# A two-layer attention and expert block: lookup-table columns packed without padding, one chunk fewer, and the widest select in two pieces at other places

## The chip, the cores and the metric

One Trainium2 chip, all 8 NeuronCores, one launch. Two cores share a sequence: each computes layer 0 for all 512 positions and layer 1's queries for its own 256. The metric is device microseconds of the slowest core.

## The reference, cut to what matters

```
x = L0_attn_x                                   # (4, 512, 256)
xn = layernorm(x)
x = x + attn0(xn) * silu(moe(xn))               # 16 heads; 7 routed experts, top 2, and one shared
xn = layernorm(x)
def ghost_linear(x, idx, lut):
    return einsum('bsh,oh->bso', x, lut[idx])   # lut has 16 entries; idx is int32
gate = ghost_linear(xn, gate_idx, lut)          # gate_idx, up_idx (688, 256)
up = ghost_linear(xn, up_idx, lut)
h = silu(gate) * up
ffn = ghost_linear(h, down_idx, lut)            # down_idx (256, 688)
x = x + attn1(xn) * silu(ffn)                   # attn1: 16 heads, low-rank queries and keys, causal
```

The change concerns `lut[idx]`: the three weight matrices of layer 1's feed-forward have to be made from 16 table entries and integer indices before the last stage.

## The kernel before, in words

The kernel is a row of stages, each with one instruction list per engine and a barrier behind it: `start` (norm, projections), `heads` for layer 0, `experts`, `between` (norm and folded weights of layer 1), `heads` for layer 1, `finish` (layer 1's feed-forward and the output).

Beside these, table chunks are worked off. The weights lie as 128 partitions by 4608 columns: gate and up, each two chunks of 128 input rows by 768 columns (688 padded), and down, six row tiles by 256 columns. They are cut in 16 chunks of 288 columns. Per chunk:
- `lut_prepare` (L273), VectorE: the index as bytes (L278), bit 0 as an integer (L279), then four mask operations on words of four bytes (L285): bits 1, 2 and 3, and last bit 4, which marks padding (index 16) and overwrites the bytes.
- `lut_leaves` (L288), GpSimd: eight leaves, each one of two table entries chosen by bit 0 (L294). In layer 1's heads GpSimd makes four and ScalarE the other four (`lut_leaves_scalar`, L298). Both count up the semaphore `leaves_done`.
- `lut_select` (L307), VectorE: three levels of `copy_predicated` (L317) over four, two and one pairs of leaves: 1152, 576 and 288 columns. It waits first for all eight leaves of the chunk (L310) and all its masks. For the last chunk the 256 padded columns are then set to zero (L321).
- `lut_high` (L324), ScalarE: the result rounded to the high part, and the load of the index two chunks ahead; `lut_low` (L333), GpSimd: the rest as the low part. Every matmul of the last stage is three: high by high, high by low, low by high (`matmul3`, L75).

Chunk 0 is worked in `start`, 1 to 5 in layer 0's heads (pairs 2 to 6), 6 to 8 in `experts`, 9 in `between`, 10 to 15 in layer 1's heads (pairs 1 to 6).

The order of work in `heads` is written out by hand, per engine, in a loop over heads h = 2p + e. A pair's chunk begins at its odd head: masks behind the later levels (L1000), ScalarE's leaves behind the last exponential (L924), GpSimd's leaves at the end of its round (L1056). The next pair's even head has, on VectorE: maxima of the scores, a reciprocal, `turns(p + 1)` (L936, the rotation of the next pair's queries, L944 to L953, and in layer 0 also of its keys), the last maximum, then the first, widest level (L1012). The odd head has its maxima, a reciprocal, the scaled outputs (L980), then the later levels (L998). GpSimd adds the halves of the rotation in layer 0 (L1038) and subtracts for the low part of the outputs (`out_low`, L1042) in both. In `experts` VectorE has the later levels, the masks and the first level at the end of an expert's round (L1311 to L1316).

In `finish` (L1521) six tiles of 128 rows of the inner dimension go through gate and up, silu, product, and down; the last tile has 48 rows of weights and 80 of zeros.

Lines that set this order in `heads`:

```
1001:                 if e == 0 and p + 1 < PAIRS:
1002:                     turns(p + 1)
1003:                 maxes(h, TILES - 1)
1011:                 if e == 0 and p - 1 in chunk_of:
1012:                     lut_select(nc, dve, g, lut, chunk_of[p - 1], FIRST_LEVEL)
```

## Time and profile before

| what | value |
|---|---|
| median of 3 runs | 426.58 us (424.97 to 426.89) |
| the profiled execution's own time | 426.02 us |
| its span, core 2 | 424.2 us; all cores 417.2 to 424.2 |
| busy share of the span | TensorE 83%, VectorE 68%, ScalarE 53%, GpSimd 43% |
| mean granted TensorE clock | 0.874, 0.864, 0.862, 0.865 on cores 0 to 3; 0.918, 0.914, 0.913, 0.934 on cores 4 to 7 |
| one layer-1 pair of heads, steady | 9.69 us, for instance from 362.65 to 372.34 |

The profile is of the slowest core. Times are microseconds from the start of the span. A row of an engine's order of time gives the start, the length, the instruction with its line, what it writes and reads, and in brackets how long the engine had been idle and which instruction released it. PE is TensorE, PEld its weight loads, DVE VectorE, ACT ScalarE, POOL GpSimd. Rows of neighbouring instructions of the same form are merged ("x2"): their length then goes from the start of the first to the end of the last.

### The profile page before, as it was taken

To read this page: it belongs to the slowest core of one execution; us is meant where nothing else is said; L and a number is where in the kernel's file an instruction comes from. 1 tells how busy PE (TensorE), PEld (TensorE's weight loads), DVE (VectorE), ACT (ScalarE), POOL (GpSimd) and SP (SyncE) were. 2 spreads that over 40 slices of the span, in tenths; PEclk is the share of its full clock that TensorE was granted. 3 is DMA by queue.
4 is the path that set the end of the run, shared out by engine and by line. 5 is a ranking of instruction groups with operands and counts; after the bars stand their busy time and mean duration, and the time that the engine had idled before them with its cause. 6 is when DMAs were issued, how large, how long until landed. Compare 5 with 4: busy or idle time off the path is not lost. (4 is left out here: it accounts for less than half of the span.)

```text
span 424.2 us, 5933 instructions; the slowest of 8 cores (417.2 to 424.2 us)
## 1 busy us (share of the span) xinstructions
PE 350.1 (83%) x1772; PEld 252.9 (60%) x1772; DVE 287.7 (68%) x620; ACT 224.0 (53%) x568; POOL 180.9 (43%) x202
## 2 busy tenths in 40 slices
PE   4754696997978988889999999959776997887695
PEld 3633374655645655468778887746554755554495
DVE  2733886589887796211998988759955788887341
ACT  3351355565574566533827364444462778887530
POOL 1604422456967764340979694140300223444200
PEclk9866977999988888888888888767896999998999
DMA  6331100330342110142373827004400011110000
GB/s 181 97 94 45 44 19 15 74 88 3 100 95 94 40 38 4 39 109 93 127 211 121 201 67 193 1 2 152 158 3 0 8 33 27 29 26 14 13 3 25
DMA packets 17128, 28.48 MB, mean 67 GB/s; under 512 B 3172, under 2 KB 9664, under 8 KB 16968
## 3 DMA queue, kind: packets, MB, share of 16 engines
q1 hardware_dynamic: 15080, 26.04, 21.5%
q10 hardware_dynamic: 2016, 2.07, 1.9%
q8 instruction: 14, 0.23, 0.2%
q14 instruction: 18, 0.15, 0.1%
HBM read 27.78 MB, written 0.32 MB: 66 GB/s over the span
## 5 line engine op out<-in xcount | busy, mean ns | idle before, releaser
L294 POOL TENSOR_SCALAR all_lut_leaf<-all_lut_bit,all_lut_steps,all_lut_table 128x288 f32<-128x288 int32 x104 | 67.5, 663 | 57.7 <-DVE all_lut_bits L285 56.7
L886 ACT ACTIVATE hd_probs<-hd_s_ps,hd_negmax 128x128 f32<-128x128 f32 (+2 forms) x96 | 51.7, 544 | 53.2 <-DVE hd_negmax L959 52.7
L959 DVE TENSOR_REDUCE hd_negmax<-hd_s_ps 128x1 f32<-128x128 f32 (+2 forms) x96 | 45.1, 502 | 17.4 <-PE hd_s_ps L814 14.1
L317 DVE COPY_PREDICATED all_lut_leaf<-all_lut_bits,all_lut_leaf 128x1152 f32<-128x1152 uint8 (+2 forms) x48 | 51.6, 1075 | 6.3 <-POOL all_lut_leaf L294 4.4
L830 PE MATMUL hd_t_ps<-all_identity,hd_probs 128*128 128x128 f32 x256 | 43.4, 297 | 13.4 <-ACT hd_probsT L895 12.7
L830 PEld LDWEIGHTS hd_t_ps<-all_identity,hd_probs 128*128 128x128 f32 x256 | 31.3, 151 | 29.0 <-issue 21.6
L336 POOL TENSOR_TENSOR all_lut_weights_lo<-all_lut_leaf,all_lut_weights_hi 128x288 fp32r<-128x288 f32 x16 | 13.2, 823 | 62.3 <-ACT all_lut_weights_hi L328 62.3
L895 ACT ACTIVATE hd_probsT<-hd_t_ps 128x128 f32<-128x128 f32 (+1 forms) x64 | 26.0, 430 | 24.3 <-PE hd_t_ps L830 24.0
L812 PE MATMUL hd_s_ps<-at0i_KE,hd_QE 128*128 128x128 f32 (+3 forms) x64 | 28.7, 565 | 8.6 <-POOL at0i_KO L1038 5.4
L1038 POOL TENSOR_TENSOR hd_QE<-all_gate,hd_RS 64x512 f32<-64x512 f32 x8 | 10.2, 1276 | 43.2 <-DVE hd_RS L947 42.4
L1042 POOL TENSOR_TENSOR head_outputs<-head_outputs_unsplit,head_outputs 128x512 fp32r<-128x512 f32 (+1 forms) x14 | 15.6, 1117 | 21.3 <-ACT head_outputs L901 21.0
L944 DVE TENSOR_TENSOR hd_RS<-hd_fold_ps,at0i_sin 128x512 f32<-128x512 f32 x16 | 11.0, 687 | 19.6 <-PE hd_fold_ps L79 19.6
L1270 DVE SCALAR_TENSOR_TENSOR moe_UL<-moe_up_ps,moe_b_up,moe_UH 128x512 fp32r<-128x512 f32 x16 | 11.2, 740 | 18.9 <-ACT moe_UH L1222 18.9
L812 PE MATMUL hd_s_ps<-at0i_KO,hd_QO 128*128 128x128 f32 (+3 forms) x64 | 23.5, 477 | 0.0
L812 PE MATMUL hd_s_ps<-at_KO,hd_QO 128*128 128x256 f32 (+1 forms) x32 | 14.4, 534 | 10.0 <-ACT hd_probs L886 10.0
L838 PE MATMUL hd_o_ps<-hd_probsT,at0i_V 128*64 128x512 f32 (+3 forms) x128 | 20.9, 473 | 1.4 <-ACT hd_probsT L895 1.4
L812 PEld LDWEIGHTS hd_s_ps<-at0i_KE,hd_QE 128*128 128x128 f32 x64 | 13.5, 252 | 12.2 <-issue 11.0
L886 ACT ACTIVATION_READ_ACCUMULATOR hd_probs<-hd_s_ps,hd_negmax 128x1 f32 x96 | 19.1, 199 | 0.0
L1140 POOL TENSOR_TENSOR moe_lo_up<-at_moe_raw_up,moe_hi_up 128x512 fp32r<-128x512 f32 x8 | 11.2, 1395 | 16.7 <-ACT moe_hi_up L1216 16.7
L838 PEld LDWEIGHTS hd_o_ps<-hd_probsT,at0i_V 128*64 128x64 f32 x128 | 9.0, 146 | 14.0 <-issue 10.8
L812 PE MATMUL hd_s_ps<-at_KE,hd_QE 128*128 128x256 f32 (+1 forms) x32 | 13.8, 514 | 4.2 <-DVE hd_QO L953 2.3
L328 ACT ACTIVATE all_lut_weights_hi<-all_lut_leaf 128x288 fp32r<-128x288 f32 x16 | 7.1, 441 | 18.9 <-DVE all_lut_leaf L317 18.6
(307 smaller groups left out, 1006.0 us busy)
## 6 DMA issues: line engine op xcount, KB each, us to landing
weights_to_fold<-in_fold SPq DMA_DIRECT2D x8, 640.0 KB, 4.6
at0i_stage_fold<-in_fold SPq DMA_DIRECT2D x8, 448.0 KB, 5.1
at_moe_raw_up<-in_w_up SPq DMA_DIRECT2D x8, 256.0 KB, 4.3
at_moe_raw_gate<-in_w_gate SPq DMA_DIRECT2D x8, 256.0 KB, 4.9
at_moe_raw_down<-in_w_down SPq DMA_DIRECT2D x8, 256.0 KB, 4.5
...
```

The costliest lines, as they stand in the source:

```text
L294: nc.gpsimd.tensor_scalar(g["leaf"][:, i, :], g["bit0"][:], g["steps"][:, i:i + 1], g["table"][:, 2 * i:2 * i + 1], ALU.mult, ALU.add).the ...
L317: nc.vector.copy_predicated(at[:, :, 0, :], mask, at[:, :, gap, :]).then_inc(lut.level_done, 1)
L336: nc.gpsimd.tensor_tensor(g["LL"][:, cols], g["leaf"][:, 0, :], plain(g["LH"][:, cols]), ALU.subtract).then_inc(lut.lo, 1)
L812: nc.tensor.matmul(out, q[:, p % 2, i * P:(i + 1) * P], kk[:, p % st.kbuf, 0:SEES[i] * P], start=True, stop=False)
L830: mm = nc.tensor.transpose(t_ps[i % 2][:, j * P:(j + 1) * P], PR[:, h % BACK, starts[i] + j, :], ident[:])
L838: mm = nc.tensor.matmul(o_ps[e * LAT:(e + 1) * LAT, FIRST[j] * P:NQ], st.V[:, j, :], PT[:, e, j, FIRST[j] * P:NQ], start=j == 0, stop=j == ...
L886: nc.scalar.activation(PR[:, h % BACK, starts[i]:starts[i + 1], :], score(h, i).rearrange("p (j n) -> p j n", j=SEES[i]), ACT.Exp, bias=NM ...
L895: nc.scalar.activation(PT[:, h % 2, 0:SEES[i], i * P:(i + 1) * P], t_ps[i % 2][:, 0:SEES[i] * P].rearrange("p (j n) -> p j n", j=SEES[i]), ...
L959: nc.vector.tensor_reduce(NM[:, h % BACK, i:i + 1], score(h, i), AX.X, ALU.max, negate=True).then_inc(s.max_done, 1)
L1042: nc.gpsimd.tensor_tensor(st.outs.lo[:, p, :], scaled(p), plain(st.outs.hi[:, p, :]), ALU.subtract).then_inc(s.o_lo, 1)
L1140: nc.gpsimd.tensor_tensor(lo[n][:, e % 2], raw[n][:, e % 2], plain(hi[n][:, e % 2]), ALU.subtract).then_inc(w_lo[n], 1)
L1270: ins = V.scalar_tensor_tensor(out=UL[:, e % 2, m, :], in0=ups[e % 2][:, m, :], scalar=b_up[:, e, m:m + 1], in1=plain(UH[:, e % 2, m, :]), ...
```

## The change

The columns of gate and up are packed, 688 instead of 768 each, so that 4288 columns are used and 15 chunks of 288 hold them. The chunk in `between` is gone, with its prepare, leaves, select, high and low part; layer 1's heads have chunks 9 to 14. The padding bit, the zeroing and the tile `zero` are gone; the last inner tile has 48 rows everywhere in `finish`. The widest level is two instructions of two pairs each. In layer 0's heads both come between the turn of the queries and that of the keys (pairs 3 to 6; in pair 7 at the old place). In layer 1's heads the first half comes ahead of the turn of the queries and the second at the old place (pairs 2 to 6; in pair 7 both at the old place).

```
-LUT_COLS = 2 * DC * INTER_PAD + IT * D
-LUT_CHUNKS = 16
-LUT_CHUNK = LUT_COLS // LUT_CHUNKS
+LUT_CHUNKS = 15
+LUT_CHUNK = 288
+LUT_COLS = LUT_CHUNKS * LUT_CHUNK
+LUT_PREPARED = 5
+SELECTS = ((1, slice(0, 2)), (1, slice(2, 4)), (2, slice(0, 2)), (3, slice(0, 1)))
+FIRST_HALF, SECOND_HALF, FIRST_LEVEL, LATER_LEVELS, ALL_LEVELS = range(0, 1), range(1, 2), range(0, 2), range(2, 4), range(0, 4)
-LUT_START, LUT_HEADS0, LUT_EXPERTS, LUT_BETWEEN, LUT_HEADS1 = 0, range(1, 6), range(6, 9), 9, range(10, 16)
+LUT_START, LUT_HEADS0, LUT_EXPERTS, LUT_HEADS1 = 0, range(1, 6), range(6, 9), range(9, 15)
...
@@ lut_prepare
-    for bit in (1, 2, 3, 0):
-        if bit == 0:
-            dve.wait_ge(lut.bits_done, 6 * chunk + 5)
-        every = sum((1 << bit if bit else LUT) << (8 * i) for i in range(WORD))
+    for bit in range(1, LUT_BITS):
+        every = sum((1 << bit) << (8 * i) for i in range(WORD))
...
@@ lut_select
     dve.wait_ge(lut.leaves_done, LUT_HALF * (chunk + 1))
-    dve.wait_ge(lut.bits_done, 6 * (chunk + 1))
-    for level in levels:
+    dve.wait_ge(lut.bits_done, LUT_PREPARED * (chunk + 1))
+    for step in steps:
+        level, part = SELECTS[step]
         pairs, gap = LUT_HALF >> level, 1 << (level - 1)
         at = leaf[:].rearrange("p (n two) c -> p n two c", n=pairs)
-        mask = bits[:, level, :].unsqueeze(1).to_broadcast([P, pairs, LUT_CHUNK])
-        wait(dve, lut.level_done, 3 * chunk + level - 1)
-        nc.vector.copy_predicated(at[:, :, 0, :], mask, at[:, :, gap, :]).then_inc(lut.level_done, 1)
-    if chunk == LUT_CHUNKS - 1 and LUT_BITS - 1 in levels:
-        dve.wait_ge(lut.level_done, 3 * LUT_CHUNKS)
-        nc.vector.copy_predicated(leaf[:, 0, LUT_CHUNK - D:], bits[:, 0, LUT_CHUNK - D:], g["zero"][:].to_broadcast([P, D])).then_inc(lut.zeroed, 1)
+        mask = bits[:, level, :].unsqueeze(1).to_broadcast([P, part.stop - part.start, LUT_CHUNK])
+        wait(dve, lut.level_done, count * chunk + (step if level > 1 else 0))
+        nc.vector.copy_predicated(at[:, part, 0, :], mask, at[:, part, gap, :]).then_inc(lut.level_done, 1)
...
@@ heads, VectorE
             def turns(p):
+                if layer == 1 and p - 2 in chunk_of:
+                    lut_select(nc, dve, g, lut, chunk_of[p - 2], FIRST_HALF)
                 for i, kind in enumerate(KINDS_ROPED):
+                    if kind == "key" and p - 2 in chunk_of:
+                        lut_select(nc, dve, g, lut, chunk_of[p - 2], FIRST_LEVEL)
...
                 if e == 0 and p - 1 in chunk_of:
-                    lut_select(nc, dve, g, lut, chunk_of[p - 1], FIRST_LEVEL)
+                    placed = () if p + 1 == PAIRS else (FIRST_LEVEL if layer == 0 else FIRST_HALF)
+                    if len(placed) < len(FIRST_LEVEL):
+                        lut_select(nc, dve, g, lut, chunk_of[p - 1], FIRST_LEVEL[len(placed):])
...
@@ between
-            lut_high(nc, act, a, g, lut, LUT_BETWEEN)
...
-            lut_prepare(nc, dve, g, lut, LUT_BETWEEN)
...
-            lut_select(nc, dve, g, lut, LUT_BETWEEN)
...
-            lut_leaves(nc, pool, g, lut, LUT_BETWEEN)
-            lut_low(nc, pool, g, lut, LUT_BETWEEN)
-            pool.wait_ge(lut.lo, LUT_BETWEEN + 1)
...
@@ finish
-    starts = (0, DC * INTER_PAD, 2 * DC * INTER_PAD)
+    starts = (0, DC * INTER, 2 * DC * INTER)
+    rows = lambda m: min(P, INTER - m * P)
...
-                        mm = matmul3(nc, gu_ps[m % 3][:, which, :], LH[:, cols], LL[:, cols], XH[:, c, :], XL[:, c, :],
+                        mm = matmul3(nc, gu_ps[m % 3][0:rows(m), which, :], LH[:, cols], LL[:, cols], XH[:, c, :], XL[:, c, :],
...
-                    mm = matmul3(nc, d_ps[m][:], LH[:, cols], LL[:, cols], HH[:, c, :], HL[:, c, :], c == 0, c == IT - 1)
+                    k = slice(0, rows(c))
+                    mm = matmul3(nc, d_ps[m][:], LH[k, cols], LL[k, cols], HH[k, c, :], HL[k, c, :], c == 0, c == IT - 1)
```

ScalarE's and VectorE's instructions of `finish` are cut to `rows(m)` partitions in the same way, and the index array is laid out to match.

## Rows read from the trace of the kernel before

**Rows 1.** Engines by stage (window, length, busy us and count per engine, PEclk, DMA share, GB/s): layer-0 heads, experts, last stage.
```profile
28.00:181.00 153.00, 127.65 (x619) 80.31 (x617) 107.11 (x252) 82.14 (x248) 80.33 (x84) 0.85 0.20 54
181.00:280.00 99.00, 93.09 (x344) 74.79 (x344) 71.29 (x97) 47.05 (x79) 57.75 (x51) 0.80 0.42 120
400.50:424.20 23.70, 18.66 (x156) 18.42 (x156) 6.05 (x16) 6.19 (x15) 0.00 (x0) 0.99 0.04 12
```

**Rows 2.** DVE in order of time, one layer-1 pair (start us, length us, instruction, idle before).
```profile
362.65 1.33 DVE L317 COPY_PREDICATED all_lut_leaf<-all_lut_bits,all_lut_leaf 128x576 f32<-128x576 uint8 x2
364.30 1.12 DVE L285 TENSOR_SCALAR all_lut_bits<-all_lut_bits 128x72 int32<-128x72 int32 x4
...
366.86 0.17 DVE L966 RECIPROCAL hd_inv_sums<-hd_sums 128x2 f32<-128x2 f32 x1 [0.52 <-ACT hd_probs L886]
366.94 0.42 DVE L944 TENSOR_TENSOR hd_RS<-hd_pj_ps,loaded_ahead 128x256 f32<-128x256 f32 x1
...
368.95 0.68 DVE L959 TENSOR_REDUCE hd_negmax<-hd_s_ps 128x1 f32<-128x512 f32 x1
369.55 1.43 DVE L317 COPY_PREDICATED all_lut_leaf<-all_lut_bits,all_lut_leaf 128x1152 f32<-128x1152 uint8 x1
371.05 0.42 DVE L959 TENSOR_REDUCE hd_negmax<-hd_s_ps 128x1 f32<-128x256 f32 x1
371.92 0.17 DVE L966 RECIPROCAL hd_inv_sums<-hd_sums 128x2 f32<-128x2 f32 x1 [0.44 <-ACT hd_probs L886]
```

**Rows 3.** DVE, the fourth mask operation of that pair, alone.
```profile
364.74 0.68 DVE L285 TENSOR_SCALAR all_lut_bits<-all_lut_bits 128x72 int32<-128x72 int32 x1
```

**Rows 4.** DVE by form, layer-1 heads: a 128x576 copy_predicated.
```profile
L317 DVE COPY_PREDICATED all_lut_leaf<-all_lut_bits,all_lut_leaf 128x576 f32<-128x576 uint8 x6 | 4.8, 798 | 0.0
```

**Rows 5.** ACT in order of time, the same layer-1 pair.
```profile
366.73 2.17 ACT L303 ACTIVATE all_lut_leaf<-all_lut_bit,all_lut_table,all_lut_steps 128x288 f32<-128x288 int32 x4
371.10 0.70 ACT L886 ACTIVATE hd_probs<-hd_s_ps,hd_negmax 128x512 f32<-128x512 f32 x1
```

**Rows 6.** POOL in order of time, the same layer-1 pair.
```profile
370.54 1.00 POOL L1042 TENSOR_TENSOR head_outputs<-head_outputs_unsplit,head_outputs 128x256 fp32r<-128x256 f32 x1 [2.70 <-ACT head_outputs L901]
```

**Rows 7.** DVE in order of time, two layer-0 pairs: key turn and wide select.
```profile
111.87 0.69 DVE L944 TENSOR_TENSOR hd_RS<-hd_fold_ps,at0i_sin 128x512 f32<-128x512 f32 x1 [1.80 <-PE hd_fold_ps L79]
...
114.30 2.50 DVE L317 COPY_PREDICATED all_lut_leaf<-all_lut_bits,all_lut_leaf 128x1152 f32<-128x1152 uint8 x1
...
130.05 0.69 DVE L944 TENSOR_TENSOR hd_RS<-hd_fold_ps,at0i_sin 128x512 f32<-128x512 f32 x1 [2.34 <-PE hd_fold_ps L79]
...
132.48 2.15 DVE L317 COPY_PREDICATED all_lut_leaf<-all_lut_bits,all_lut_leaf 128x1152 f32<-128x1152 uint8 x1
```

**Rows 8.** POOL in order of time, the leaves and the query add behind them, same pairs.
```profile
106.70 4.52 POOL L294 TENSOR_SCALAR all_lut_leaf<-all_lut_bit,all_lut_steps,all_lut_table 128x288 f32<-128x288 int32 x8 [0.20 <-DVE all_lut_bits L285]
...
123.82 4.52 POOL L294 TENSOR_SCALAR all_lut_leaf<-all_lut_bit,all_lut_steps,all_lut_table 128x288 f32<-128x288 int32 x8 [0.20 <-POOL all_lut_weights_lo L336]
128.60 1.28 POOL L1038 TENSOR_TENSOR hd_QE<-all_gate,hd_RS 64x512 f32<-64x512 f32 x1 [0.26 <-POOL all_lut_leaf L294]
```

**Rows 9.** Who waited for whom from 78 to 160 us (total us, times, longest).
```profile
PE hd_t_ps L830 <- ACT hd_probsT L895: 8.1, 5, 2.7
```

**Rows 10.** DVE in the experts stage: a wide select, then two operations against POOL.
```profile
230.23 2.56 DVE L317 COPY_PREDICATED all_lut_leaf<-all_lut_bits,all_lut_leaf 128x1152 f32<-128x1152 uint8 x1 [0.97 <-POOL all_lut_leaf L294]
...
233.98 3.41 DVE L1294 TENSOR_TENSOR moe_G<-moe_UP,all_gate 128x512 f32<-128x512 f32 x2
```

**Rows 11.** POOL at the same place in the experts stage.
```profile
231.41 2.48 POOL L1140 TENSOR_TENSOR moe_lo_gate<-at_moe_raw_gate,moe_hi_gate 128x512 fp32r<-128x512 f32 x1
...
235.10 1.74 POOL L1140 TENSOR_TENSOR moe_lo_up<-at_moe_raw_up,moe_hi_up 128x512 fp32r<-128x512 f32 x1
```

**Rows 12.** DVE between the layers: the normalise behind the select.
```profile
292.04 1.29 DVE L445 TENSOR_TENSOR all_gate<-all_gate,be_rstd 128x512 f32<-128x512 f32 x2 [0.37 <-ACT be_rstd L464]
```

**Rows 13.** DVE, last pair of layer 1: the zeroing.
```profile
393.01 0.50 DVE L321 COPY_PREDICATED_SCALAR all_lut_leaf<-all_lut_bits,all_zero 128x256 f32 x1
```

More of the change, by code:

```diff
@@ L290, in lut_leaves @@
     pool.wait_ge(lut.steps_done, 1)
-    pool.wait_ge(lut.bits_done, 6 * chunk + 2)
+    pool.wait_ge(lut.bits_done, LUT_PREPARED * chunk + 2)
     wait(pool, lut.lo, chunk)
@@ L298, in lut_leaves_scalar @@
 def lut_leaves_scalar(nc, act, g, lut, chunk, leaves):
-    act.wait_ge(lut.bits_done, 6 * chunk + 2)
+    act.wait_ge(lut.bits_done, LUT_PREPARED * chunk + 2)
     wait(act, lut.lo, chunk)
@@ L1538, in up @@
                     for c in range(DC):
-                        cols = slice(starts[which] + c * INTER_PAD + m * P, starts[which] + c * INTER_PAD + (m + 1) * P)
-                        mm = matmul3(nc, gu_ps[m % 3][:, which, :], LH[:, cols], LL[:, cols], XH[:, c, :], XL[:, c, :],
+                        cols = slice(starts[which] + c * INTER + m * P, starts[which] + c * INTER + m * P + rows(m))
+                        mm = matmul3(nc, gu_ps[m % 3][0:rows(m), which, :], LH[:, cols], LL[:, cols], XH[:, c, :], XL[:, c, :],
                                      c == 0, c == DC - 1)
@@ L1563, in high @@
                 act.wait_ge(s.h_done, m + 1)
[L1564 removed]
+                k = slice(0, rows(m))
+                nc.scalar.activation(HH[k, m, :], HF[k, m % 2, :], ACT.Copy).then_inc(s.h_hi, 1)
             nc.scalar.preload_act_table_set(SILU)
@@ L1656, in layouts @@
     f["lane"] = np.arange(EXPERTS, 0, -1, dtype=np.float32)[None]
-    def padded(i, rows, cols):
-        o = np.full((rows, cols), LUT, np.int32)
-        o[:i.shape[0], :i.shape[1]] = i
-        return chunks(o).reshape(P, -1)
-    f["index"] = np.concatenate([padded(d["L1_ffn_gate_idx"].T, D, INTER_PAD), padded(d["L1_ffn_up_idx"].T, D, INTER_PAD),
-                                 padded(d["L1_ffn_down_idx"].T, INTER_PAD, D)], 1)
+    down = np.zeros((INTER_PAD, D), np.int32)
+    down[:INTER] = d["L1_ffn_down_idx"].T
+    f["index"] = np.zeros((P, LUT_COLS), np.int32)
+    f["index"][:, :LUT_USED] = np.concatenate([chunks(i.astype(np.int32)).reshape(P, -1) for i in (
+        d["L1_ffn_gate_idx"].T, d["L1_ffn_up_idx"].T, down)], 1)
     f["index"] = np.ascontiguousarray(f["index"].reshape(P, LUT_CHUNKS, LUT_CHUNK).transpose(1, 0, 2))
```

28 lines of the change are left out of this document (13 added, 15 removed).

## The prediction

> **What bounds the kernel now.** I read the windows by stage first, then each stage's order of time, engine by engine, then the waits. The sum is made against the profiled execution: span 424.2 us, its own time 426.02, 0.56 under the median of the runs. About 0.5% (2.1 us) is what a measurement of this kernel can tell from no change.
>
> In the experts TensorE is busy 93.1 of 99 us and in the last stage the matmuls follow each other at 0.12 us [rows 1], so work taken from other engines there buys nothing. Both head stages leave TensorE idle for a sixth of their time or more, and are bound by loops over several engines.
>
> Layer 1's heads repeat every 9.69 us. From ScalarE's last exponential of a pair it is ScalarE that runs without a gap: four leaves (366.73 to 368.90), query copies, exponentials, until 371.9 [rows 5]. VectorE waits for that end at 371.92 [rows 2]; then it runs without a gap through the later levels, the masks and the last maximum, which releases ScalarE again. While ScalarE has its turn, VectorE has about 1 us idle (0.52 and 0.44) around the turn of the queries, one maximum and the wide select.
>
> Layer 0's heads: TensorE makes the keys, VectorE waits for them (1.80 and 2.34 us), turns them, takes a maximum, and only then comes the wide select, 2.50 and 2.15 us [rows 7], ahead of the three maxima of the odd head. TensorE pays at its transposes: 8.1 us in five waits [rows 9].
>
> **The change, part by part.**
>
> *No chunk between the layers.* The normalise that follows that select waits 0.37 us for ScalarE's rstd anyway [rows 12]: masks, leaves and select lie under TensorE's and ScalarE's chain. 0, in a range of -0.5 (the one ScalarE copy) to 0. If the norm's chain were faster, the select's 2.8 us would come to light.
>
> *Packed columns, last tile of 48 rows.* As many matmuls of 256 columns as before, so 0; the bound is the twelve weight loads of 48 columns made free, 12 x 0.118 [rows 1], -1.4. The Trainium skill, "TensorE: Matmul & The Clock Gate", LDWEIGHTS, says a load takes time by its columns: 40 ns for 48 against 107 for 128. Over 12 loads its sum would be -0.8 if loads set the pace. PEld and PE are equally busy here [rows 1], so the row leaves it open.
>
> *Fourth mask operation gone.* It begins at 364.74 and takes 0.68 [rows 3], while the four together take 1.12 [rows 2]: it is held while GpSimd subtracts. Without it the last maximum starts some 0.7 us sooner, on layer 1's loop, in all five full turns. One more mask set ahead of them gives -0.5. In layer 0 it lies under TensorE's queries: 0.
>
> *Layer 1: first half of the select ahead of the turn of the queries.* Its wait asks for all eight leaves of the chunk, and four are ScalarE's, ready at 368.90 [rows 5]. VectorE is there at 366.94 [rows 2]. So it stands 2 us with everything queued behind: turn, last maximum, second half, next maximum. A half is 0.80 us [rows 4] and its successor starts 0.08 before its end, as after every row here. First half 368.93; turn of the queries 369.65 instead of 366.94; the turn keeps its 2.01, so the maximum is at 371.66 and frees the exponential at 372.34, not 371.10; second half 372.26; next maximum 372.98; reciprocal 373.32 instead of 371.92: +1.40. Less the 0.7 of the mask: +0.7 per pair, five pairs (2 to 6), **+3.5**. The slack is used up: from 368.93 VectorE is the loop.
>
> There is a collision in it. GpSimd's subtraction of outputs starts at 370.54 [rows 6]; the turn, moved later, ends with two additions from about 370.86. If these are held to GpSimd's end at 371.3 or so, it is +0.4, in four of the pairs. Bounds 0 and +0.7 (the row's 1.00 us in full). I take 0.4, **+1.6**, because VectorE operations are held in that way in the experts: two that add to 3.41 [rows 10], against 1.29 for a pair of the same size that nothing holds [rows 12].
>
> *Layer 0: whole wide select between query turn and key turn*, four pairs. It fills the wait for the keys if the leaves are there. In the second pair shown they end at 128.34 [rows 8], the keys come at 130.05 [rows 7]. One undivided select that starts before GpSimd's next addition (0.26 behind the leaves) would take 1.4 and be free. But it is in two pieces, and in the experts the two engines take strict turns: the additions of GpSimd stretch to 1.74 each while two VectorE operations reach 3.41 [rows 10, 11]. So first half 128.37 to 129.17, GpSimd's addition 1.28 [rows 8], second half to 131.2: key turn 1.1 late, select's 2.07 gone from behind: -1.0. In the first pair leaves end at 111.22, key turn at 114.0 instead of 111.87: +2.1 against 2.4, so -0.3. The other two pairs lie near these (-0.75, -1.2 by the same steps). Sum **-3.3**. Bounds: 0, and -6.2, where the pieces are not parted and TensorE's wait (1.6 us a time [rows 9]) is all that can be had. The last pair keeps its place.
>
> *Zeroing gone*: 0.50 us of VectorE [rows 13] ahead of the last pair's maximum; TensorE is busy beside most of it: -0.3, between 0 and -0.5. The POOL memset at the start: 0, it is under the loads.
>
> *Experts.* The select in two pieces meets a busy GpSimd: today 2.56 us, 1.2 of it held [rows 10], then up to 1.3 more. Three times, against 0.6 less for masks. VectorE has about 1.3 us idle per two experts and results are wanted an expert later, so 0, at worst +2.
>
> *Index loads*: one fewer on ScalarE's queue; chunks 9 and 10 now come in the experts, long before use. 0. The split adds 0.07 in two undisturbed places: +0.1.
>
> Sum: 3.5 + 1.6 - 0.5 - 0.3 - 3.3 + 0.1 = **+1.1 us** on 424.2. I take +1.2 on the median: **427.8 us**.
>
> On the hold: rows 3, 10 and 11 show it first. The Trainium skill, "SBUF — State Buffer", Who interferes with whom, says that whichever of VectorE (two SBUF inputs, against a GpSimd instruction that reads SBUF) and GpSimd issues first has the shared pair for its whole instruction and the other stops. The rows agree; by that rule dividing the select opens a place for GpSimd, and the sum is the +1.1 above; were the rule not at work here it would be -3.4.
>
> **The rivals.**
>
> *A, no parting (faster).* The second half is queued tight and keeps its place, and layer 1's subtraction finds the turn done. Layer 0 then gives -6.2, layer 1 +2.7: -3.5, about 423.2 us. For it: 0.08 us overlap of VectorE's successors. Against it: the turns taken in [rows 10, 11].
>
> *B, GpSimd gets in first (slower).* One mechanism: in the layer-0 gap GpSimd's query addition is taken before the first half, so two additions lie in the select. Place: between leaves' end and addition, 0.26 us [rows 8]. The key turn is then 1.28 later still, layer 0's 3.3 is gone, and the experts' VectorE, held likewise, falls behind by 0.8: 431.9 us. It decides once the select starts over 0.26 us after the leaves, which happens where the query turn ends after them.
>
> *C, the stall is not there.* If ScalarE's leaves were ready in time, the mask's 0.7 would be a gain in six pairs: -4.5 with layer 0's -3.3, near 419. Against it: 368.90 against 366.94.
>
> *D, all of it hidden.* The removed work lay under other work and the moved pieces fall in idle time: 426.6.
>
> **How the numbers follow.** Forecast 0.45, A 0.20, B 0.20, C 0.07, D 0.08. Of the forecast's, 0.05 lies over +2.1 us, the collision being dearer. Faster by over 0.5%: A and C, 0.27. Within: 0.40 + 0.08 = 0.48. Slower: 0.20 + 0.05 = 0.25. The range goes from a little beyond A, 422.6, to B, 432.0; C and the outer ends of A and B stay outside. The forecast's own range is 426 to 429.5.
>
> **What the changed profile would show.** Layer 1: VectorE's first half-select idle some 2 us, released by ScalarE's leaf; the period of a pair near 10.4 to 10.8 us instead of 9.69; three mask operations of 0.19, none of 0.68; GpSimd's subtraction beside a long query addition. Layer 0: half-selects on both sides of a GpSimd addition, key turns 1 to 2 us behind the keys, TensorE's waits at the transposes (8.1 us) more than a third smaller. Between the layers: the same length. Last stage: the same 23.7 us. The prediction is wrong if layer 1's pairs keep 9.69 or less, if layer 0 gains over 5 us or nothing, or if the stretch between the layers moves by over 1 us.

## The result, and the profile after

The changed kernel takes 427.01 us (median of 20 runs, 425.62 to 431.56) beside 426.02 for the kernel before (20 runs): 1.004 of it, 95% interval 1.0022 to 1.0058. Run again beside the last experiments, on another chip, it took 0.998 (0.9946 to 1.0007). By the bound of 0.5% that is no change. In some executions the cores of one die or of both are granted a lower clock and take longer; the ratios, and the medians in the table of the experiments, are of the other executions alone. But nearly every stage moved, and the movements cancel.

| stage, us, median of the eight cores | before | changed |
|---|---|---|
| layer 0's heads, first to last chunk's subtraction | 62.8 | 61.3 |
| end of that stretch, from the span's start | 168.2 | 165.0 |
| experts, first GpSimd subtraction to the mean matmuls | 96.6 | 98.2 |
| between the layers, to the first query projection | 34.9 | 35.5 |
| layer 1's heads, to the first gate matmul | 84.3 | 87.1 |
| of these, one pair | 9.68 | 10.54 |
| start of the last stage | 398.7 | 399.1 |

Each number is a difference of start times: GpSimd's subtractions for the table chunks, its first weight subtraction in the experts, and the first matmul of each later stage. The later tables are made in the same way. A median hides that the cores differ, mostly with TensorE's granted clock: the experts took 96.0 us on cores 4 to 7 of the kernel before, whose clock was never at 0.81 there, and 97.1 to 98.4 on cores 0 to 3, whose clock was; the changed kernel has 98.2 on all eight. The stretch between the layers took 34.9 to 36.0 us before, and in the changed kernel 35.5 on six cores and 32.5 on two.

The window of the experts, changed kernel, slowest core (columns as in [rows 1]):

```profile
181.00:280.00 99.00, 87.98 (x340) 68.44 (x339) 70.95 (x97) 45.96 (x78) 55.12 (x51) 0.91 0.39 120
```

The experts' TensorE is busy 88 us, 5 less, at a higher granted clock (0.91 against 0.80), and yet they are not shorter. The last stage, from its first matmul to the end, takes 22.9 to 23.3 us before and 23.2 to 23.5 in the changed kernel.

Layer 1's pair, all engines in order of time, that answers to [rows 2, 5, 6]:

```profile
365.35 2.17 ACT L303 ACTIVATE all_lut_leaf<-all_lut_bit,all_lut_table,all_lut_steps 128x288 f32<-128x288 int32 x4
365.48 0.17 DVE L964 RECIPROCAL hd_inv_sums<-hd_sums 128x2 f32<-128x2 f32 x1 [0.51 <-ACT hd_probs L880]
367.55 0.80 DVE L318 COPY_PREDICATED all_lut_leaf<-all_lut_bits,all_lut_leaf 128x576 f32<-128x576 uint8 x1 [1.90 <-ACT all_lut_leaf L303]
...
369.15 0.73 POOL L1042 TENSOR_TENSOR head_outputs<-head_outputs_unsplit,head_outputs 128x256 fp32r<-128x256 f32 x1 [1.98 <-ACT head_outputs L895]
369.44 0.72 DVE L951 TENSOR_TENSOR hd_QE<-all_gate,hd_RS 64x256 f32<-64x256 f32 x1
...
371.14 0.78 DVE L318 COPY_PREDICATED all_lut_leaf<-all_lut_bits,all_lut_leaf 128x576 f32<-128x576 uint8 x1
...
374.17 0.41 DVE L285 TENSOR_SCALAR all_lut_bits<-all_lut_bits 128x72 int32<-128x72 int32 x3
```

VectorE has its reciprocal done by 365.65 and stands 1.90 us, until ScalarE's four leaves end; only then the first half of the select runs, and the turn of the queries behind it. The query addition beside GpSimd's subtraction takes 0.72 us, its twin without it 0.42. The three masks take 0.41 together.

Layer 0, one pair of the changed kernel, that answers to [rows 7, 8]:

```profile
126.40 2.58 DVE L318 COPY_PREDICATED all_lut_leaf<-all_lut_bits,all_lut_leaf 128x576 f32<-128x576 uint8 x2 [1.89 <-POOL all_lut_leaf L294]
126.63 1.69 POOL L1038 TENSOR_TENSOR hd_QE<-all_gate,hd_RS 64x512 f32<-64x512 f32 x1 [0.26 <-POOL all_lut_leaf L294]
128.39 1.70 POOL L1038 TENSOR_TENSOR hd_QO<-all_gate,hd_RS 64x512 f32<-64x512 f32 x1
128.88 0.67 DVE L942 TENSOR_TENSOR hd_RS<-hd_fold_ps,at0i_sin 128x512 f32<-128x512 f32 x1
...
130.70 1.67 DVE L957 TENSOR_REDUCE hd_negmax<-hd_s_ps 128x1 f32<-128x512 f32 x4
```

The halves run from 126.40 to 128.98, two times 0.8 us of work in 2.58. GpSimd's two additions, 1.28 each by [rows 8], take 1.69 and 1.70. The engines take turns. The maxima follow at once, four in a row, with no select between them.

The waits of TensorE from 78 to 160 us, the window of [rows 9]:

```profile
PE hd_t_ps L824 <- ACT hd_probsT L889: 5.2, 5, 1.4
```

In sum they are 5.2 us against 8.1. The window ends ahead of the last pair, whose select was not moved: with that pair's wait the sums are 8.0 and 8.8 (to 168 us).

The experts, VectorE and GpSimd, that answer to [rows 10, 11]:

```profile
226.72 3.72 DVE L318 COPY_PREDICATED all_lut_leaf<-all_lut_bits,all_lut_leaf 128x576 f32<-128x576 uint8 x2 [0.97 <-POOL all_lut_leaf L294]
227.92 1.84 POOL L1140 TENSOR_TENSOR moe_lo_gate<-at_moe_raw_gate,moe_hi_gate 128x512 fp32r<-128x512 f32 x1
229.72 1.84 POOL L1140 TENSOR_TENSOR moe_lo_down<-at_moe_raw_down,moe_hi_down 128x512 fp32r<-128x512 f32 x1
230.33 1.40 DVE L1270 SCALAR_TENSOR_TENSOR moe_UL<-moe_up_ps,moe_b_up,moe_UH 128x512 fp32r<-128x512 f32 x2
...
231.64 3.42 DVE L1294 TENSOR_TENSOR moe_G<-moe_UP,all_gate 128x512 f32<-128x512 f32 x2
```

The select, 2.56 before, takes 3.72 in halves.

TensorE's weight loads and matmuls of the last stage, by form:

```profile
L80 PEld LDWEIGHTS fi_gu_ps<-at_own_normed_hi,all_lut_weights_hi 128*128 128x128 f32 x20 | 3.8, 188 | 2.0 <-issue 2.0
L80 PEld LDWEIGHTS fi_gu_ps<-at_own_normed_hi,all_lut_weights_hi 128*48 128x48 f32 x4 | 0.5, 121 | 0.0
L80 PE MATMUL fi_gu_ps<-at_own_normed_hi,all_lut_weights_hi 128*128 128x256 f32 x20 | 5.7, 285 | 1.7 <-PEq L114 1.7
L80 PE MATMUL fi_gu_ps<-at_own_normed_hi,all_lut_weights_hi 128*48 128x256 f32 x4 | 1.1, 278 | 0.0
```

A load of 48 columns takes 121 ns, one of 128 takes 188; its matmul takes 278 against 285.

### The profile page after: what moved, and what is told of

It is laid out like the page before. It is cut to its first block and busy times, and to the rows that moved or that the text cites. A ratio compares the mean times of both kernels' runs of the same rounds, so it can differ in the third digit from the quotient of the medians.

```text
span 424.1 us, 5913 instructions; the slowest of 8 cores (418.7 to 424.1 us)
## 1 busy us (share of the span) xinstructions
PE 340.2 (80%) x1772; PEld 242.6 (57%) x1772; DVE 280.3 (66%) x610; ACT 223.3 (53%) x567; POOL 172.2 (41%) x192
## 5 line engine op out<-in xcount | busy, mean ns | idle before, releaser
L294 POOL TENSOR_SCALAR all_lut_leaf<-all_lut_bit,all_lut_steps,all_lut_table 128x288 f32<-128x288 int32 x96 | 62.4, 665 | 44.9 <-DVE all_lut_bits L285 42.1
L318 DVE COPY_PREDICATED all_lut_leaf<-all_lut_bits,all_lut_leaf 128x576 f32<-128x576 uint8 (+1 forms) x60 | 55.4, 941 | 22.8 <-POOL all_lut_leaf L294 12.0
L957 DVE TENSOR_REDUCE hd_negmax<-hd_s_ps 128x1 f32<-128x128 f32 (+2 forms) x96 | 44.5, 501 | 14.8 <-PE hd_s_ps L808 11.9
L824 PE MATMUL hd_t_ps<-all_identity,hd_probs 128*128 128x128 f32 x256 | 40.4, 281 | 13.5 <-ACT hd_probsT L889 12.4
L824 PEld LDWEIGHTS hd_t_ps<-all_identity,hd_probs 128*128 128x128 f32 x256 | 29.0, 143 | 28.1 <-issue 20.6
L806 PE MATMUL hd_s_ps<-at0i_KE,hd_QE 128*128 128x128 f32 (+3 forms) x64 | 26.4, 527 | 8.6 <-POOL at0i_KO L1038 5.3
L1038 POOL TENSOR_TENSOR hd_QE<-all_gate,hd_RS 64x512 f32<-64x512 f32 x8 | 11.9, 1489 | 42.7 <-DVE hd_RS L945 41.9
L806 PE MATMUL hd_s_ps<-at0i_KO,hd_QO 128*128 128x128 f32 (+3 forms) x64 | 22.1, 455 | 2.7 <-ACT hd_probs L880 2.7
L1235 ACT ACTIVATE moe_GH<-moe_G 128x512 fp32r<-128x512 f32 x16 | 9.6, 633 | 18.9 <-DVE moe_G L1294 18.8
L806 PEld LDWEIGHTS hd_s_ps<-at0i_KE,hd_QE 128*128 128x128 f32 x64 | 12.3, 229 | 11.8 <-issue 10.4
L80 PE MATMUL moe_down_ps<-moe_GH,moe_hi_down 128*128 128x512 f32 x32 | 14.1, 440 | 4.4 <-DVE moe_GL L1299 4.4
```

Source lines behind the costliest of these rows:

```text
L80: nc.tensor.matmul(out, w_hi, x_hi, start=first, stop=False)
L294: nc.gpsimd.tensor_scalar(g["leaf"][:, i, :], g["bit0"][:], g["steps"][:, i:i + 1], g["table"][:, 2 * i:2 * i + 1], ALU.mult, ALU.add).the ...
L318: nc.vector.copy_predicated(at[:, part, 0, :], mask, at[:, part, gap, :]).then_inc(lut.level_done, 1)
L806: nc.tensor.matmul(out, q[:, p % 2, i * P:(i + 1) * P], kk[:, p % st.kbuf, 0:SEES[i] * P], start=True, stop=False)
L824: mm = nc.tensor.transpose(t_ps[i % 2][:, j * P:(j + 1) * P], PR[:, h % BACK, starts[i] + j, :], ident[:])
L957: nc.vector.tensor_reduce(NM[:, h % BACK, i:i + 1], score(h, i), AX.X, ALU.max, negate=True).then_inc(s.max_done, 1)
```

## The experiments

Twelve runs were made, in three groups of four; c0 is the changed kernel and c3 is b3's kernel once more; each group shared a chip with the kernel before, which took 426.4, 429.7 and 428.7 us there, and the last group had the changed kernel in it. Ratios are to the kernel before, with 95% intervals. The last column gives the stages that moved against the changed kernel. As the changed kernel itself stood at 1.004 and 0.998 on two chips, the stages, most of which repeat to 0.1 us on cores that were granted the same clock, are the firmer reading. The stretch between the layers moves between 32.5 and 35.6 us with the clock and is left out of the column.

| run | median us | ratio | stages |
|---|---|---|---|
| a1_wide_late | 419.95 | 0.980 (0.975, 0.984) | layer 1 87.1 to 80.1 |
| a2_half_waits_gpsimd | 425.44 | 0.994 (0.990, 0.997) | layer 1 to 85.0 |
| a3_layer0_one_piece | 425.72 | 0.992 (0.989, 0.995) | layer 0 61.3 to 59.5 |
| a4_fourth_mask | 431.40 | 1.013 (1.008, 1.018) | layer 1 to 92.1 |
| b1_experts_one_piece | 427.19 | 0.993 (0.991, 0.996) | experts 98.2 to 96.0 |
| b2_between_again | 431.35 | 1.004 (1.001, 1.006) | none of those in the column |
| b3_best | 417.63 | 0.972 (0.969, 0.974) | layer 0 to 60.2, experts to 96.2, layer 1 to 80.8 |
| b4_layer0_late | 442.57 | 1.029 (1.025, 1.032) | layer 0 to 71.8 |
| c0_changed_again | 427.54 | 0.998 (0.995, 1.001) | none |
| c1_layer0_late_one_piece | 432.04 | 1.010 (1.006, 1.014) | layer 0 to 64.1 |
| c2_packed_only | 423.71 | 0.989 (0.984, 0.994) | layer 0 to 64.1, experts to 96.8, layer 1 to 80.3 |
| c3_best_again | 417.55 | 0.976 (0.970, 0.981) | layer 0 to 60.2, experts to 96.2, layer 1 to 80.2 |

**Layer 1's wide level at its old place.**

```diff
-                if layer == 1 and p - 2 in chunk_of:
-                    lut_select(nc, dve, g, lut, chunk_of[p - 2], FIRST_HALF)
...
-                    placed = () if p + 1 == PAIRS else (FIRST_LEVEL if layer == 0 else FIRST_HALF)
+                    placed = () if p + 1 == PAIRS or layer == 1 else FIRST_LEVEL
```

> Only layer 1's first half-select goes back behind the last maximum, where both halves then stand; everything else is as in the changed kernel. Theory (the stall in front of the turn of the queries is what layer 1 pays): the idle 1.90 us of VectorE ahead of the half-select is gone, GpSimd's subtraction no longer meets the query additions, and the fourth mask operation, which held VectorE 0.7 us, stays away. The period of a pair is 9.69 less 0.7, about 9.0 us, instead of 10.54; layer 1 is 6 to 7 us shorter than in the changed kernel; the time is 420.5 us beside 426.0 before and 427.0 changed. Rival (ScalarE's chain sets the period and the mask lay in slack): the period is 9.69 again, gain 3 to 4 us, about 423.5 us. Second rival (the stall is waited out elsewhere anyway): period stays over 10.3 us, 427 us.

Measured: period 8.97, layer 1 80.1 us, 419.95 us. Its VectorE, same stretch of a pair:

```profile
361.86 0.17 DVE L962 RECIPROCAL hd_inv_sums<-hd_sums 128x2 f32<-128x2 f32 x1 [0.52 <-ACT hd_probs L880]
361.94 0.42 DVE L940 TENSOR_TENSOR hd_RS<-hd_pj_ps,loaded_ahead 128x256 f32<-128x256 f32 x1
...
364.20 0.68 DVE L955 TENSOR_REDUCE hd_negmax<-hd_s_ps 128x1 f32<-128x512 f32 x1
364.80 1.48 DVE L318 COPY_PREDICATED all_lut_leaf<-all_lut_bits,all_lut_leaf 128x576 f32<-128x576 uint8 x2
```

The turn of the queries follows the reciprocal at once, and the 1.90 us are gone. The stall with its collision costs 10.54 - 8.97 = 1.57 us a pair, the packing gives 9.68 - 8.97 = 0.71.

**The half-select waits for GpSimd's leaves alone.**

```diff
@@ lut_leaves_scalar
-                             scale=g["steps"][:, i:i + 1]).then_inc(lut.leaves_done, 1)
+                             scale=g["steps"][:, i:i + 1]).then_inc(lut.leaves_scalar, 1)
...
@@ lut_select
-    dve.wait_ge(lut.leaves_done, LUT_HALF * (chunk + 1))
+    dve.wait_ge(lut.leaves_done, LUT_HALF * (chunk + 1) - 4 * max(0, chunk + 1 - LUT_HEADS1[0]))
+    if chunk in LUT_HEADS1 and steps != FIRST_HALF:
+        dve.wait_ge(lut.leaves_scalar, 4 * (chunk + 1 - LUT_HEADS1[0]))
```

> The first half-select stays ahead of the turn of the queries but waits for the four leaves that GpSimd writes, which are all that it reads; the second half waits for ScalarE's four too. In the changed kernel ScalarE's leaves end at 367.5 and GpSimd's at 367.2 us of the pair shown. Theory (it is the place that is wrong, not which engine's leaves are asked for): the half starts 0.35 us earlier, five times, so 1.5 to 2 us less than the changed kernel, 425.2 us, and VectorE's idle ahead of it is about 1.5 us, released by GpSimd. Rival (what I wrote in the prediction, that the wait for all eight leaves, four of them ScalarE's, is the cause): most of the 1.9 us stall is gone, some 6 us less, near 421 us.

Measured: period 10.33, layer 1 2.1 us shorter. The half-select:

```profile
365.59 0.81 DVE L320 COPY_PREDICATED all_lut_leaf<-all_lut_bits,all_lut_leaf 128x576 f32<-128x576 uint8 x1 [1.56 <-POOL all_lut_leaf L294]
```

It stood 1.56 us, now for GpSimd. Both engines begin their four leaves within half a microsecond, so whose leaves the wait names hardly matters; that the select stands ahead of the turn does. Between the period's 0.21 and the wait's 0.34 lies a dearer collision: the second addition now takes 0.84.

**The fourth mask back.**

```diff
-LUT_PREPARED = 5
+LUT_PREPARED = 6
...
+    dve.wait_ge(lut.bits_done, LUT_PREPARED * chunk + 5)
+    nc.vector.tensor_scalar(words[:, 0, :], words[:, 0, :], 0x0f0f0f0f, None, ALU.bitwise_and).then_inc(lut.bits_done, 1)
```

> A fourth mask operation per chunk is put back (an AND in place that leaves the values of the lowest byte plane in use as they are), all else as in the changed kernel. Theory (in layer 1 it is held by GpSimd's subtraction and lies on the loop): it takes 0.6 to 0.8 us in five pairs, the period goes from 10.54 to 11.2 us, 3 to 3.5 us more than the changed kernel, 430.3 us. Rival (there is slack behind the masks): the operation appears with 0.7 us, the period stays 10.54, the time 427.

Measured: period 11.26, layer 1 92.1 us. VectorE and GpSimd there:

```profile
374.83 0.84 POOL L333 TENSOR_TENSOR all_lut_weights_lo<-all_lut_leaf,all_lut_weights_hi 128x288 fp32r<-128x288 f32 x1 [4.53 <-ACT all_lut_weights_hi L325]
375.04 0.69 DVE L287 TENSOR_SCALAR all_lut_bits<-all_lut_bits 128x72 int32<-128x72 int32 x1
```

The operation is held to 0.69 us by GpSimd's subtraction, and the loop pays 0.72 a pair. In the last pair the interval goes from 8.94 to 10.14, so 1.20, and the way to the first subtraction from 29.1 to 29.6. The kernel before, with the zeroing too, has 10.24 in the last pair: the zeroing's part is 0.10. Layer 0 keeps its 61.3 us.

**Layer 0's select undivided, in the new place.** A set of chunks whose wide level is one instruction of four pairs, used by four more kernels:

```diff
+IN_ONE = (*LUT_HEADS0,)
...
+        if chunk in IN_ONE:
+            if step == 0:
+                continue
+            if step == 1:
+                part = slice(0, LUT_HALF // 2)
```

> The wide select of layer 0's five chunks is one instruction again, in the same new place between query turn and key turn; start, experts and layer 1 keep two pieces. Theory (GpSimd's addition gets between the halves and the key turn is late by it): the select takes 1.4 instead of 2.6 us where it starts ahead of GpSimd's addition, the key turn comes about 1.1 us sooner, and three to four pairs gain 0.7 each: 2 to 3 us less than the changed kernel, about 424.5 us. Rival (GpSimd is taken first, as in the experts): the select lasts 2.6 us as now, and both additions or one lie ahead of it: no change, 427. Rival (TensorE does not wait for the key turn by then): select shorter, time the same.

Measured: layer 0 59.5 us, 1.8 less by the medians. One pair:

```profile
124.90 1.47 DVE L325 COPY_PREDICATED all_lut_leaf<-all_lut_bits,all_lut_leaf 128x1152 f32<-128x1152 uint8 x1 [1.91 <-POOL all_lut_leaf L296]
125.12 2.34 POOL L1045 TENSOR_TENSOR hd_QE<-all_gate,hd_RS 64x512 f32<-64x512 f32 x1 [0.26 <-POOL all_lut_leaf L296]
126.25 0.68 DVE L949 TENSOR_TENSOR hd_RS<-hd_fold_ps,at0i_sin 128x512 f32<-128x512 f32 x1
...
127.54 1.28 POOL L1045 TENSOR_TENSOR hd_QO<-all_gate,hd_RS 64x512 f32<-64x512 f32 x1
```

The select starts 0.22 us ahead of GpSimd's addition and takes 1.47; the addition beside it takes 2.34, as it is the one that stands; the key turn starts 1.35 behind the select's start instead of 2.48. The Trainium skill, "SBUF — State Buffer", Who interferes with whom, has the shared port pair locked for a whole instruction by whoever came first. The two rows agree.

**The experts' selects undivided.** `IN_ONE = (*LUT_EXPERTS,)`.

> The wide select of the three chunks in the experts is one instruction again; all else as in the changed kernel. In its trace the two halves there take 3.62, 3.72 and 3.69 us against 2.51, 2.56 and 2.56 for the undivided one before. Theory (each half waits out one GpSimd instruction, and the experts' VectorE has no room for it): the first of the two stretches between table chunks goes back from 21.3 to 20.2 us and the one ahead of it from 39.2 to 38.2, the experts are 2 us shorter, the time is 425 us. Rival (the experts are bound by TensorE's matmuls, as the prediction had it, and the 1.6 us came with a lower clock): both stretches stay, time 427.

Measured: the way to the first subtraction 38.1 us and the next interval 20.2, 39.2 and 21.3 in the changed kernel; experts 96.0. VectorE at the place shown above:

```profile
226.70 2.56 DVE L325 COPY_PREDICATED all_lut_leaf<-all_lut_bits,all_lut_leaf 128x1152 f32<-128x1152 uint8 x1 [0.98 <-POOL all_lut_leaf L296]
229.14 1.40 DVE L1277 SCALAR_TENSOR_TENSOR moe_UL<-moe_up_ps,moe_b_up,moe_UH 128x512 fp32r<-128x512 f32 x2
230.46 3.44 DVE L1301 TENSOR_TENSOR moe_G<-moe_UP,all_gate 128x512 f32<-128x512 f32 x2
```

In both kernels the select starts at 226.7. Undivided it lets the next low part start at 229.14 and the gated product at 230.46, against 230.33 and 231.64 in halves: 1.2 us each, and both are on TensorE's way. Of the three chunks the first two pass it on; the third interval is 20.2 in both. By time the kernel is 0.993 of the one before; no changed kernel ran beside it.

**The work between the layers again.** A sixteenth chunk, its padding not read, goes back where chunk 9 stood.

```diff
+            lut_high(nc, act, a, g, lut, LUT_BETWEEN)
...
+            lut_prepare(nc, dve, g, lut, LUT_BETWEEN)
...
+            lut_select(nc, dve, g, lut, LUT_BETWEEN)
...
+            lut_leaves(nc, pool, g, lut, LUT_BETWEEN)
+            lut_low(nc, pool, g, lut, LUT_BETWEEN)
```

> A sixteenth chunk (padding columns, not read by the last stage) is worked between the layers again: three masks, leaves, select in two pieces, one copy and one subtraction, one index load more; all else as in the changed kernel. Theory (it lies under the chain of the norm): the stretch from the mean matmuls to the first query projection keeps its length, 35.5 us or 34.9 where TensorE's clock is the same, time 427 within 0.5. Rival (the select and its halves are on the way to the normalise): 0.5 to 2 us more, up to 429.

Measured: 35.4 to 35.6 us for the stretch on all eight cores. That looks like the changed kernel's 35.5, but the changed kernel has it on six cores only, and which cores have it follows TensorE's clock in the norm. Sorted by how long the variance matmuls at the start of the stretch take:

| variance matmuls | with the chunk (before, b2) | without it (the other twelve traces) |
|---|---|---|
| 2.0 to 2.4 us, granted clock 0.81 to 1.00 | 34.9 to 36.0 us, 10 cores | 32.5 to 33.4 us, 66 cores |
| 3.2 to 3.6 us, granted clock 0.55 to 0.62 | 35.5 to 35.6 us, 6 cores | 35.3 to 36.4 us, 30 cores |

Where the norm is slow the chunk is hidden. Where it is fast the chunk costs about 1.5 to 3 us. VectorE with the chunk (b2, core 0):

```profile
285.05 2.84 DVE L318 COPY_PREDICATED all_lut_leaf<-all_lut_bits,all_lut_leaf 128x576 f32<-128x576 uint8 x4
287.78 1.28 DVE L440 TENSOR_TENSOR all_gate<-all_gate,be_rstd 128x512 f32<-128x512 f32 x2
```

And without it (the changed kernel again, c0, core 0):

```profile
290.07 1.30 DVE L440 TENSOR_TENSOR all_gate<-all_gate,be_rstd 128x512 f32<-128x512 f32 x2 [1.52 <-ACT be_rstd L459]
```

On both cores the variance matmuls take 1.99 us. With the chunk the normalise stands right behind the selects, without a wait, 9.25 us after the stretch's first matmul. Without it the normalise waits 1.52 us for ScalarE and starts at 7.83. The stretches are 35.6 and 32.8: half of the 2.8 us is there at the normalise, and where the other half arises was not followed. In the kernel before it is the same: on six of its eight cores the normalise follows the select with no idle time, for instance on core 4:

```profile
285.98 2.81 DVE L317 COPY_PREDICATED all_lut_leaf<-all_lut_bits,all_lut_leaf 128x1152 f32<-128x1152 uint8 x3
288.68 1.28 DVE L445 TENSOR_TENSOR all_gate<-all_gate,be_rstd 128x512 f32<-128x512 f32 x2
```

**Layer 0's select at its old place, divided and undivided.**

```diff
-                    if kind == "key" and p - 2 in chunk_of:
-                        lut_select(nc, dve, g, lut, chunk_of[p - 2], FIRST_LEVEL)
...
-                    placed = () if p + 1 == PAIRS else (FIRST_LEVEL if layer == 0 else FIRST_HALF)
+                    placed = () if p + 1 == PAIRS or layer == 0 else FIRST_HALF
```

> Layer 0's wide select goes back behind the last maximum, in two pieces; all else as in the changed kernel. Theory (the gap ahead of the key turn saves what the prediction gave it): layer 0 is 3 to 3.5 us longer from the first to the last of its chunks' subtractions, 64.5 instead of 61.3, the time 430.2 us. Rival (the gain of layer 0 came from the mask or the clock, not from the move): 61.3 again, time 427. Rival (the key turn is held as much as the select saves): 0 to 1 us.

> Layer 0's wide select stands behind the last maximum and is undivided, as before the change; the rest is as in the changed kernel. With the earlier runs it completes a square: new place in two pieces 61.3 us between layer 0's first and last subtraction, new place undivided 59.5, old place in two pieces 71.8. Theory (division and place act together: at the old place two halves let GpSimd's key addition in, TensorE waits longer and its granted clock falls to 0.76): 62.8 us as in the kernel before, granted clock 0.85 or more, so the time is 2 to 4 us over the changed kernel's, 430. Rival (the old place is what costs): 68 us or more and 437 us or more. Rival (the lost mask or zeroing gave layer 0 its gain): under 62 us.

Measured, layer 0's stretch with all five chunks:

| | undivided | in two pieces |
|---|---|---|
| old place | 62.8 (before), 64.1 (c1) | 71.8 (b4) |
| new place | 59.5 (a3) | 61.3 (changed) |

I had expected 64.5 of the divided select at the old place. It is 7 us worse. These medians mix cores of different granted clock, and the clock of single cores takes the parts apart. On eight cores (4 to 7 of c1 and of c2) the clock is 0.81 through the whole stretch, and the undivided select at the old place takes 64.4 to 64.5 us. At the same clock the undivided select at the new place takes 60.4 to 60.5 (ten cores of a3, b3 and c3), and the halves at the new place 60.7 to 60.8 (ten cores). The halves at the old place have no such core: all eight fall from 0.81 to 0.50 for 7.0 to 14.8 us of the stretch and take 71.0 to 73.4. The stretch on one core each of c1, c3 and b4, and on b4's longest (columns as in [rows 1]):

```profile
105.60:170.10 64.50, 59.19 (x288) 36.62 (x289) 47.79 (x106) 39.48 (x120) 44.84 (x53) 0.81 0.22 61
104.10:164.50 60.40, 58.83 (x288) 36.59 (x289) 46.70 (x106) 39.72 (x120) 44.87 (x53) 0.81 0.24 65
107.70:178.70 71.00, 62.29 (x290) 38.60 (x290) 50.44 (x109) 40.13 (x120) 44.20 (x53) 0.78 0.18 55
109.20:182.50 73.30, 65.23 (x292) 40.02 (x292) 49.83 (x110) 40.13 (x120) 44.18 (x52) 0.75 0.17 54
```

From the first row to the second TensorE's busy time stays, 59.2 and 58.8 us, and its idle time goes from 5.3 to 1.6: the new place gives 4 us with no help of the clock. From the first to the third the idle time grows by 3.4, and the busy time by 3.1 as 7.0 us are at 0.50. The 3.4 agrees with what the halves are held: they meet GpSimd's key addition and take 3.3 us instead of 2.2, in three of the stretch's selects.

TensorE's long waits at the transposes in order of time, in the packing alone (c2, core 0, every select undivided at its old place):

```profile
101.88 1.73 PE L831 MATMUL hd_t_ps<-all_identity,hd_probs 128*128 128x128 f32 x7 [2.36 <-ACT hd_probsT L896]
119.53 0.96 PE L831 MATMUL hd_t_ps<-all_identity,hd_probs 128*128 128x128 f32 x7 [2.35 <-ACT hd_probsT L896]
135.97 1.73 PE L831 MATMUL hd_t_ps<-all_identity,hd_probs 128*128 128x128 f32 x7 [2.72 <-ACT hd_probsT L896]
152.80 1.63 PE L831 MATMUL hd_t_ps<-all_identity,hd_probs 128*128 128x128 f32 x7 [2.46 <-ACT hd_probsT L896]
```

The same in the changed kernel, slowest core:

```profile
102.30 0.95 PE L824 MATMUL hd_t_ps<-all_identity,hd_probs 128*128 128x128 f32 x7 [1.39 <-ACT hd_probsT L889]
118.55 0.95 PE L824 MATMUL hd_t_ps<-all_identity,hd_probs 128*128 128x128 f32 x7 [1.40 <-ACT hd_probsT L889]
134.81 0.95 PE L824 MATMUL hd_t_ps<-all_identity,hd_probs 128*128 128x128 f32 x7 [1.39 <-ACT hd_probsT L889]
150.26 0.96 PE L824 MATMUL hd_t_ps<-all_identity,hd_probs 128*128 128x128 f32 x7 [0.56 <-ACT hd_probsT L889]
163.00 0.95 PE L824 MATMUL hd_t_ps<-all_identity,hd_probs 128*128 128x128 f32 x7 [2.81 <-ACT hd_probsT L889]
```

With the select gone from ahead of the odd head's maxima, these waits are 1.39, 1.40, 1.39 and 0.56 instead of 2.36, 2.35, 2.72 and 2.46. The last pair, whose select was not moved, has the longest wait now, 2.81. And the clock, by windows of 2.5 us (columns as above). The packing alone, behind its third wait:

```profile
137.50:140.00 2.50, 2.50 (x11) 1.72 (x11) 1.84 (x8) 1.71 (x5) 1.06 (x2) 0.65 0.37 84
```

The changed kernel, slowest core, behind its third wait of 1.4 us and behind the 2.81:

```profile
135.00:137.50 2.50, 2.50 (x18) 1.95 (x17) 2.46 (x9) 1.48 (x3) 0.43 (x1) 1.00 0.11 32
...
165.00:167.50 2.50, 2.50 (x8) 0.70 (x6) 1.62 (x5) 1.51 (x4) 1.57 (x2) 0.50 0.40 133
```

And another core of it, core 0, at its fourth wait of 0.56 us:

```profile
149.52 1.62 PE L824 MATMUL hd_t_ps<-all_identity,hd_probs 128*128 128x128 f32 x7 [0.56 <-ACT hd_probsT L889]
150.00:152.50 2.50, 2.50 (x12) 2.07 (x11) 2.46 (x7) 1.43 (x4) 1.10 (x2) 0.50 0.31 67
```

After three of the packing's four waits the granted clock of this core falls, as in the window shown (1.00 is the level of 2.4 GHz, 0.50 that of 1.2). On three cores of the changed kernel it stays at 1.00 until the 2.81; on the other five it falls to 0.50 at the wait of 0.56. So a long wait is not the condition for a fall. Over the stretch the packing's core 0 is at 0.50 for 7.3 us and the changed kernel's core 0 for 3.4. The new place gives 3.3 to 4.6 us undivided by the medians, 4.0 where the clock is 0.81 throughout, and 10.5 in halves, part of it through the clock. The Trainium skill, "TensorE: Matmul & The Clock Gate", Part 1, has the array at half rate after idling and at full rate after steady work. The rows agree in part: the falls to 0.50 come at waits, but on five cores at one of only 0.56 us.

c1 took 4.5 us more than the changed kernel by time and 4.0 by its stages, and at the same granted clock of 0.81 its layer 0 is 3.7 longer.

**The packing alone, and the best.** The packing alone has every wide select undivided at its old place. The best has layer 0's in the new place as well.

> Only the packing: 15 chunks, none between the layers, three masks, no zeroing, last tile of 48 rows; every wide select undivided and at its old place. Theory (of the packing only the fourth mask and the zeroing are on a path, both in layer 1): layer 1 80.1 us instead of 84.4, all other stages as before, so 4 to 4.5 us less than the kernel before, 0.990 of it. Rival (the work between the layers, the weight loads of the last tile too): another 1 to 2 us, 0.986. Rival (nothing of it is on a path): 1.000.

> Three things together against the changed kernel: layer 1's wide select stands behind the last maximum again, undivided; the experts' is undivided; layer 0's stays in its new place, undivided. The packed columns, 15 chunks and three masks stay. Theory (the three costs are independent): 7.1 us for the stall, 1.8 to 2.7 for layer 0's undivided select and 2 for the experts' sum to 11 to 12 us less than the changed kernel, 415.5 us, 0.975 of the kernel before. Rival (the layers' gains overlap with a lower granted clock of TensorE in the experts or between the layers): only 7 to 9 us, 418 to 420. Rival (one undivided select of 1.4 us ahead of ScalarE's exponential in layer 1 costs more than two halves): period over 9.0 us.

> The kernel b3_best once more, beside the packing alone and the changed kernel on one chip; it differs from the packing alone by the place of layer 0's undivided select. Theory: 0.972 to 0.976 of the kernel before; below the packing alone by what the gap in layer 0 gives, 3.3 us and some 1 to 3 more where TensorE's granted clock in layer 0 is higher for it. Rival (the gap only moves a wait): equal to the packing alone within 1 us.

> The changed kernel itself, as the measure for the three kernels beside it on the same chip. Every theory: 1.004 of the kernel before (1.002 to 1.006), layer 0 from first to last subtraction 61.3 us, experts 98.2, layer 1 87.1.

Measured: the packing alone has layer 1 at 80.3 us and is 0.989 of the kernel before, 3.8 us under the changed kernel on the same chip. The best took 417.63 and 417.55 us, 0.972 and 0.976: on that chip 6.2 under the packing alone and 10.0 under the changed kernel. It beats both. Layer 1's period is 8.97 with one piece or two.

## Why the prediction came out as it did

The total, 427.8, was close to the 427.0 measured by luck, since misses cancel: layer 1 came 1.5 us cheaper than predicted, and the way from layer 0 to the experts was 1.5 shorter, which the prediction had not in it; against these stand 1.6 of the experts by the medians (2.2 at a like clock) and 0.6 between the layers.

- *Layer 1's stall and collision.* The mechanism is shown by a1 and the rows. Its size was 1.57 us a pair, where the prediction had 1.40 + 0.40. The period, 10.54, lies in the range given. In naming ScalarE's leaves it had the releaser right but not the remedy: a2.
- *The fourth mask*: 0.70 a pair predicted, 0.71 (a1) and 0.72 (a4) measured, and ahead of the first subtraction the predicted 0.5 (a4). The last pair was mis-sized: 1.20 instead of 0.7. The zeroing gave 0.10 and not 0.3.
- *Layer 1 together*: predicted +3.5 + 1.6 - 0.5 - 0.3 = +4.3, measured +2.8. Most of the miss is in the four full periods, 0.86 longer each instead of 1.1; the last interval is 1.3 shorter instead of 1.0.
- *Experts*: this step failed. "Results are wanted an expert later, so 0, at worst +2": they are wanted at once. b1 gives 2.2 us, 1.1 for each of the first two chunks, beyond the "at worst". The 1.2 us that a half-select is held was worked out rightly; the cover named for it, VectorE's 1.3 us idle, was not one, since the low part for TensorE stands behind the select in the queue.
- *Layer 0*: -3.3 predicted, -3.2 measured at the last subtraction (another 1.5 us on the way to the experts can't be put down to the change: core 7 of the kernel before has 13.1 us there and its others 14.5 to 14.8, the changed kernel 13.1 on five cores and 14.7 on three). The parting is shown by a3: its last subtraction comes 2.7 us sooner (165.0 to 162.3), where the two ends of the prediction lay 2.9 apart; on cores at 0.81 throughout, the stretch gains only 0.3 by it. The sign that the prediction named came: in the window of [rows 9] the waits are 5.2 us instead of 8.1, over a third less. Behind the window the last pair's wait grew. Missing altogether is the clock: at the old place the same halves bring 7 to 15 us at 0.50 and cost 7.7 us (c1 to b4), which was not foreseen.
- *Between the layers*: this step failed in part. "0, in a range of -0.5 to 0" rested on the normalise's wait of 0.37 us in [rows 12], which is core 2's; six of the eight cores have no such wait. The sentence beside it came true: where the norm is faster, the select comes to light, 1.5 to 3 us of it (b2 and its table). On two cores the stretch moved by 2.4 us, which by the prediction's own words is a sign of being wrong. The medians show 34.9 and 35.5, since the changed kernel had the slow norm on six cores and the kernel before on two.
- *Packed columns, zeroing's memset, last tile*: no change seen, as predicted. For the last tile the row had left it open: by the Trainium skill, "TensorE: Matmul & The Clock Gate", LDWEIGHTS, a load takes its columns over 1.2 in ns, and an estimate from that (107 ns for 128 columns, 40 for 48) is 0.8 us for twelve shorter loads. Measured are 188 and 121 ns, both longer than the page's, but with the same difference of 67 ns. The matmuls keep their pace, and the stage its 23 us.
- *The rivals.* A (no parting) falls by the 2.58 us of the halves, B (GpSimd first) by 126.40 before 126.63, and as much in the other moved pairs, C (no stall) by the 1.90 us. D (all hidden), 426.6, is nearer to the measured 427.0 than the forecast and is wrong in both layers and in the experts: a1, a3, a4 and b1 each move their stage.

What stays open: what decides at which clock a core runs the variance matmuls, and with it whether the stretch between the layers takes 32.5 or 35.5 us without the chunk; and why the clock of b4 falls to 0.50 in every core while that of c1's cores 4 to 7 never does in layer 0.
